# A two-layer gated attention and expert kernel: attention exponentials of the last two streams apart, identity transposes at the head, new orders of issue

**Trace summary.** The page is one execution under the profiler, slowest core; times in us unless marked ns, Lnnn a source line. Parts: engine busy times, 40 slices in busy tenths (PEclk is TensorE's granted clock), DMA queues, the critical chain, the costliest instruction groups (busy, mean ns, idle before and its releaser), DMA issues.

```text
span 211.4 us, 3700 instructions
## 1 busy us (share of the span) xinstructions
PE 201.4 (95%) x1101; PEld 167.2 (79%) x1101; DVE 165.9 (78%) x545; ACT 168.0 (79%) x406; POOL 93.9 (44%) x140
## 2 busy tenths in 40 slices
PE   8999999999999988969999999969999999999993
PEld 8687888998999767857888888758877888888882
DVE  2657867988899998789698998837878768776874
ACT  3697996887874878788658999898988788999990
POOL 4655899989995783110035853971230300000000
PEclk9999999999999999999999999999999999999999
DMA  4786420132240000000005200300000422410001
GB/s 129 200 188 197 113 74 0 54 93 82 78 139 10 2 0 5 0 0 3 0 31 194 83 0 0 99 0 3 0 0 0 131 71 79 125 48 2 0 3 50
DMA packets 15353, 12.07 MB, mean 57 GB/s; under 512 B 1694, under 2 KB 12246, under 8 KB 15334
## 3 DMA queue, kind: packets, MB, share of 16 engines
q1 hardware_dynamic: 15334, 11.84, 19.2%
HBM read 11.28 MB, written 0.56 MB: 56 GB/s over the span
## 4 chain that ended last, share of the span: by engine, by line
PE 80%; DVE 9%; ACT 6%; issue 3%; ACTq 0%; DVEq 0%
PE PS L1497 19%; PE PS L1202 9%; PE PS L1204 8%; PE PS L1203 8%; PE PS L1328 5%; PE PS L1303 4%; PE PS L1197 4%; PE PS L1288 2%; PE PS L1320 2%; PE PS L1321 2%; PE PS L1209 2%; PE PS L1440 2%; PE PS L1338 2%; PE PS L1340 1%; PE PS L1339 1%
## 5 line engine op out<-in xcount | busy, mean ns | idle before, releaser
L1073 DVE TENSOR_TENSOR hl<-c_tok,hh 128x512 fp32r<-128x512 f32 x63 | 44.8, 713 | 16.5 <-ACT c_tok L732 15.6
L729 ACT ACTIVATE hh<-PS,vec 128x512 fp32r<-128x512 f32 x63 | 43.6, 692 | 10.5 <-PE PS L1204 6.3
L732 ACT ACTIVATE c_tok<-PS,vec 128x512 f32<-128x512 f32 x63 | 43.3, 688 | 0.0
L1202 PE MATMUL PS<-xh,w1h 128*128 128x512 f32 x64 | 26.0, 407 | 2.5 <-ACT c_tok L732 1.8
L498 POOL TENSOR_TENSOR rs<-ve,neg_half 128x2 f32<-128x2 f32 x12 | 10.3, 859 | 36.4 <-DVE ve L949 36.2
L1204 PE MATMUL PS<-xh,w1l 128*128 128x512 f32 x64 | 25.2, 394 | 0.0
L1203 PE MATMUL PS<-xl,w1h 128*128 128x512 f32 x64 | 25.1, 393 | 0.0
L1497 PE MATMUL PS<-hh,w2h 128*128 128x512 f32 x60 | 24.6, 410 | 0.0
L1497 PE MATMUL PS<-hh,w2l 128*128 128x512 f32 x60 | 23.9, 398 | 0.0
L1497 PE MATMUL PS<-hl,w2h 128*128 128x512 f32 x60 | 23.7, 394 | 0.0
L1202 PEld LDWEIGHTS PS<-xh,w1h 128*128 128x128 f32 x64 | 12.0, 188 | 5.4 <-ACT c_tok L732 2.0
(11 more groups left out here) (261 smaller groups left out, 550.8 us busy)
## 6 DMA issues: line engine op xcount, KB each, us to landing
wbc<-gates_dram SPq DMA_DIRECT2D x16, 256.0 KB, 3.5
w1r<-in_L_ffn_W SPq DMA_DIRECT2D x8, 256.0 KB, 2.7
w2r<-in_L_ffn_W SPq DMA_DIRECT2D x8, 256.0 KB, 2.8
x_tok<-in_x SPq DMA_DIRECT2D x2, 256.0 KB, 3.4
c_tok<-in_ctx SPq DMA_DIRECT2D x2, 256.0 KB, 3.7
late<-in_L_xattn_Wo SPq DMA_DIRECT2D x1, 512.0 KB, 6.0
wbc<-in_L_ffn_We SPq DMA_DIRECT2D x1, 512.0 KB, 6.1
out_x<-pn_tok SPq DMA_DIRECT2D x1, 256.0 KB, 3.9
```

Source lines behind the costliest of these rows:

```text
L729: act.activation(hh[n % NH][:, :], up_bank(n), ACT.Gelu, bias=b)
L732: act.activation(hx[n % 2], up_bank(n), ACT.Gelu, bias=b).then_inc(gelu_ready, 1)
L1073: dve.tensor_tensor(hl[n % NH][:, :], hx[n % 2], hh[n % NH][:, :].bitcast(f32), ALU.subtract).then_inc(hl_ready, 1)
L1202: pe.matmul(bank, xhi, whi, start=True, stop=False)
```

**Starting point.**

- time, median of 3 runs: 213.15 us (213.02 to 213.46)
- time of the profiled execution: 213.29 us
- its span in the profile: 211.4 us
- TensorE matmuls (PE), busy: 201.4 us, 95%
- VectorE (DVE), busy: 165.9 us, 78%
- ScalarE (ACT), busy: 168.0 us, 79%
- GpSimd (POOL), busy: 93.9 us, 44%
- granted TensorE clock, mean: 1.0

**Reference program.**

```python
x = x + tanh(g_xattn[0]) * L0_xattn(layernorm(x), ctx, ...)   # 3 rounds of slot attention with a GRU cell
x = x + tanh(g_ffn[0])   * L0_ffn(layernorm(x), ...)          # 8 experts, top 2, linear
x = x + tanh(g_xattn[1]) * L1_xattn(layernorm(x), ctx, ctx, ...)
x = x + tanh(g_ffn[1])   * L1_ffn(layernorm(x), ...)

def L0_xattn(slots, P, ...):              # slots, P: (4, 256, 128)
    Pn = rmsnorm(P, input_norm_w); k = Pn @ Wk.T; v = Pn @ Wv.T
    for _ in range(3):
        q = rmsnorm(slots, slot_norm_w) @ Wq.T
        attn = softmax(einsum('bkd,bmd->bkm', q, k) * 128 ** -0.5, axis=-2)
        attn = attn / (sum(attn, axis=-1, keepdims=True) + 1e-6)
        slots = gru_cell(einsum('bkm,bmd->bkd', attn, v), slots, ...)
    return slots

def L1_xattn(query, key, value, ...):     # one head of 64, the context tiled 16 times into Wo
    q, k, v = query @ Wq + bq, key @ Wk + bk, value @ Wv + bv
    attn = softmax(einsum('bqd,bkd->bqk', q, k) / 8, axis=-1)
    return tile(einsum('bqk,bkd->bqd', attn, v), (1, 1, 16)) @ Wo + bo

def L1_ffn(x, ...):                       # 1024 tokens, D 128, hidden 512, 8 experts, all of them computed
    logits = x @ Wr + br                  # softmax over the top 2, zero elsewhere -> weights
    h = gelu(einsum('td,edh->eth', x, W1) + b1[:, None, :])      # exact gelu
    return einsum('etd,te->td', einsum('eth,ehd->etd', h, W2) + b2[:, None, :], weights)
```

**Modification.** Only the order and the head change; the arithmetic of the result stays. On ScalarE `attn_exps(2)` and `attn_exps(3)` stood back to back between gelu 19 and gelu 20; now gelus 19, 20 and 21 stand between them, so that the exponentials' table and the gelus' table are each loaded twice there instead of once. On TensorE `weight_columns(2)` and `attend(2)` come ahead of `weight_columns(3)` and `attend(3)`. The 9 blank products at the head, which needed only a cleared tile, and the one further on, become 14 transposes of the identity, which wait for the identity. All four engines' lists get another order: the rounds of slot attention, the experts, the norms, the last half and the tail. `load_gelu` (the first load of the gelus' table) moves ahead of `normalise(0, 3)` and `reset_gate(2, 3)`.

```diff
@@ -70,7 +70,6 @@
 
         ident = sb("ident", [P, P])
         center = sb("center", [P, P + 1])
-        blank = sb("blank", [P, P])
         neg_half = sb("neg_half", [P, NT])
         inv_d = sb("inv_d", [P, 1])
         gelu_col = sb("gelu_col", [P, 1])
...
-        WARM = 9
+        WARM = 14
...
-            squares(3, 3); query_columns(0); hidden(3, 3); exps(2, 3); slot_values(2, 3); rstd_rows(3, 3)
-            normalise(1, 2); attn_exps(0); query_columns(1); weight_columns(0); exps(3, 3); attn_exps(1)
-            slot_values(3, 3); update_columns(2, 3); weight_columns(1); update_columns(3, 3); normalise(0, 3)
-            reset_gate(2, 3); load_gelu(); normalise(1, 3); reset_gate(3, 3); norm_high(0, 3); norm_high(1, 3)
-            update_gate(2, 3); candidate(2, 3); update_gate(3, 3); candidate(3, 3)
-            for n in range(0, 4):
...
+            normalise(0, 2); rstd_rows(2, 3); squares(3, 3); query_columns(0); exps(2, 3); hidden(3, 3)
+            rstd_rows(3, 3); slot_values(2, 3); normalise(1, 2); attn_exps(0); query_columns(1); exps(3, 3)
+            weight_columns(0); slot_values(3, 3); attn_exps(1); weight_columns(1); update_columns(2, 3)
+            update_columns(3, 3); load_gelu(); normalise(0, 3); reset_gate(2, 3); reset_gate(3, 3); norm_high(0, 3)
+            normalise(1, 3); update_gate(3, 3); norm_high(1, 3); candidate(3, 3); update_gate(2, 3); candidate(2, 3)
+            gelu(0); gelu(1); router_tanh(0); gelu(2); attn_keys(2); gelu(3); norm_high(2, 1); attn_keys(3)
+            for n in range(4, 7):
                 gelu(n)
-            attn_keys(2); router_tanh(0); gelu(4); attn_keys(3); norm_high(2, 1); gelu(5); gelu(6); norm_high(3, 1)
-            route_tanh(2); gelu(7); gelu(8); route_tanh(3); scale_experts(2, 0); gelu(9); scale_experts(3, 0)
-            gelu(10); scale_experts(2, 1); gelu(11); gelu(12); scale_experts(3, 1)
-            for n in range(13, 16):
+            route_tanh(2); norm_high(3, 1); gelu(7); gelu(8); scale_experts(2, 0); gelu(9); route_tanh(3)
+            scale_experts(2, 1); gelu(10); scale_experts(3, 0); gelu(11); scale_experts(3, 1)
+            for n in range(12, 15):
                 gelu(n)
-            normalise(2, 2); gelu(16); query_columns(2); gelu(17); normalise(3, 2); query_columns(3); gelu(18)
-            gelu(19); attn_exps(2); attn_exps(3); gelu(20); weight_columns(3); gelu(21); gelu(22); weight_columns(2)
-            for n in range(23, 27):
+            normalise(2, 2); gelu(15); query_columns(2); gelu(16); normalise(3, 2); gelu(17); gelu(18)
+            query_columns(3); attn_exps(2); gelu(19); gelu(20); weight_columns(2); gelu(21); attn_exps(3); gelu(22)
+            weight_columns(3)
+            for n in range(23, 28):
                 gelu(n)
-            normalise(3, 3); gelu(27); normalise(2, 3); norm_high(3, 3); gelu(28); norm_high(2, 3)
+            normalise(2, 3); normalise(3, 3); gelu(28); norm_high(2, 3); norm_high(3, 3)
             for n in range(29, 32):
                 gelu(n)
...
-            dve.memset(blank[:, :], 0.0).then_inc(blank_ready, 1)
...
-            gelu_low(58); add_output(13); gelu_low(59); gelu_low(60); gate_output(14); gelu_low(61); add_output(14)
-            gelu_low(62); gelu_low_half(0); gelu_low_half(1); add_sum(1); last_output(0); last_output(1)
...
+            add_output(13); gelu_low(60); gate_output(14); gelu_low(61); add_output(14); gelu_low(62)
+            gelu_low_half(0); gelu_low_half(1); last_output(0); add_sum(1); last_output(1); store_sum(0, 1)
+            store_sum(1, 1)
...
-            def warm_up(n):
-
-                for _ in range(n):
-                    pe.matmul(PS[:, 3, 0:P], blank[:, :], blank[:, :], start=True, stop=True)
+            def warm_up():
+
+                for _ in range(WARM // MT):
+                    transposes(PS[:, 3, :], lambda j: ident[:, :], MT)
...
-            pe.wait_ge(blank_ready, 1)
-            warm_up(WARM)
             pe.wait_ge(id_ready, 1)
-            context_columns(0); vec_a_(); slot_query_keys(); warm_up(1); state_transposes(); input_transposes(); slot_keys(0)
...
-            norm_columns(0, 2); hidden(3, 3); mean_squares(3, 3); attn_scores(0); rstd_rows(3, 3); scores(3, 3)
-            updates(2, 3); norm_columns(1, 2); weight_columns(0); attn_scores(1); attend(0); state_gates(3, 3)
-            update_columns(2, 3); weight_columns(1); updates(3, 3); attend(1); update_columns(3, 3)
-            update_gates(2, 3); candidate(2, 3); update_gates(3, 3); norm_columns(0, 3); norm_columns(1, 3)
-            candidate(3, 3); up(0); router(0); up(1); slot_tokens(2); up(2); attn_keys(2); slot_tokens(3); down(0)
-            router_tokens(0); up(3); down(1); up(4); attn_values(2); down(2); up(5); attn_keys(3); attn_values(3)
-            down(3); gate_columns(0); norm_columns(2, 1); up(6); norm_columns(3, 1); down(4); route_logits(2)
-            experts(2, 0, 0); up(7); down(5); up(8); down(6); route_logits(3); experts(2, 0, 1); experts(3, 0, 0)
-            experts(3, 0, 1); up(9); down(7); up(10); experts(2, 1, 0); down(8); experts(2, 1, 1); up(11); down(9)
-            experts(3, 1, 0); up(12); experts(3, 1, 1); down(10)
-            for n in range(13, 17):
+            warm_up()
+            context_columns(0); vec_a_(); slot_query_keys(); state_transposes(); slot_keys(0); first_columns(0)
...
+            experts(1, 1, 1); scores(2, 3); norm_columns(0, 2); hidden(3, 3); mean_squares(3, 3); state_gates(2, 3)
+            attn_scores(0); rstd_rows(3, 3); scores(3, 3); state_gates(3, 3); norm_columns(1, 2); updates(2, 3)
+            weight_columns(0); attn_scores(1); attend(0); updates(3, 3); weight_columns(1); update_columns(2, 3)
+            update_columns(3, 3); attend(1); update_gates(2, 3); update_gates(3, 3); candidate(2, 3)
+            norm_columns(0, 3); candidate(3, 3); norm_columns(1, 3); up(0); router(0); up(1); slot_tokens(2); up(2)
+            router_tokens(0); slot_tokens(3); attn_keys(3); down(0); attn_keys(2); up(3); down(1); attn_values(2)
+            attn_values(3); norm_columns(2, 1); up(4); gate_columns(0); down(2); norm_columns(3, 1); up(5); down(3)
+            up(6); route_logits(2); down(4); up(7); experts(2, 0, 0); down(5); up(8); route_logits(3)
+            experts(2, 0, 1); down(6); up(9); experts(2, 1, 0); experts(2, 1, 1); down(7); experts(3, 0, 0); up(10)
+            experts(3, 0, 1); down(8); up(11); experts(3, 1, 0); experts(3, 1, 1); down(9)
+            for n in range(12, 16):
                 up(n)
                 down(n - LAG)
-            norm_columns(2, 2); up(17); down(15); up(18); attn_scores(2); norm_columns(3, 2); down(16); up(19)
-            attn_scores(3); down(17); up(20); down(18); up(21); down(19); weight_columns(2); weight_columns(3); up(22)
-            attend(3); down(20); up(23); down(21); attend(2)
-            for n in range(24, 28):
+            norm_columns(2, 2); up(16); down(14); up(17); down(15); up(18); attn_scores(2); norm_columns(3, 2)
+            down(16); up(19); attn_scores(3); down(17); up(20); weight_columns(2); down(18); up(21); down(19)
+            attend(2); up(22); down(20); up(23); weight_columns(3); down(21); up(24); attend(3); down(22)
+            for n in range(25, 29):
                 up(n)
                 down(n - LAG)
...
-            sum_tokens(1); down(62); down_half(0); down_half(1); last_tokens(0, 1); last_tokens(1, 1)
+            down(62); down_half(0); sum_tokens(1); down_half(1); last_tokens(0, 1); last_tokens(1, 1)
```

More of the change, by code:

```diff
@@ L552, in _ @@
+            add_output(1); norm_rstd(2, 2); sum_experts(3, 1); norm_rstd(3, 2); add_output(2); split_down(6)
+            add_output(3); split_up(7); split_down(7); add_output(4); norm_rstd(2, 3); norm_rstd(3, 3); add_output(5)
             add_output(6)
@@ L1169, in _ @@
-            for n in range(20, 23):
-                gelu_low(n)
-            add_attention(3); norm_stats(3, 3); gelu_low(23); add_attention(2); norm_offset(3, 3); gelu_low(24)
-            norm_stats(2, 3); gelu_low(25); norm_offset(2, 3); normalise_odd(3, 3); normalise_odd(2, 3); gelu_low(26)
-            gate_output(5); gelu_low(27); norm_low(3, 3); norm_low(2, 3); gelu_low(28); gelu_low(29); router_bias(1)
-            gelu_low(30); router_top(1); gelu_low(31); router_gates(1); gelu_low(32); gelu_low(33); gate_columns(1)
@@ L1175, in _ @@
-            gate_output(6); gelu_low(34); gate_output(7)
-            for n in range(35, 38):
+            first_stats(1); context_norm(0); context_ms(1); scale_scores(0, 1); first_norm(2); row_inverse(0, 1)
+            first_norm(3); scale_scores(1, 1); value_gates_low(); scale_updates(0, 1); row_inverse(1, 1)
+            update_low(0, 1); scale_updates(1, 1); query_columns(); reset_state(0, 1); candidate(0, 1)
+            update_low(1, 1); keep_slots(0, 1); new_part(0, 1); attn_bias(); new_slots(0, 1); reset_state(1, 1)
@@ new lines, in _ @@
+            for n in range(18, 22):
```

(35 more changed lines are left out.)

176 lines of the change are left out of this document (83 added, 93 removed).

**Forecast.** The prediction took TensorE to bound the kernel (busy 201.4 of 211.4 us). From 213.15 us it added 1.6 for the exponentials, took off 0.3 for the head and 0.9 for the new order: 213.5 us, range 211.6 to 215.3.

**Effect.** The edit cost 2.4% of the run time.

The changed kernel took 218.48 us (median of 3 runs, 217.70 to 218.66) where the kernel before took 213.15: a ratio of 1.024, 95% interval 1.021 to 1.027, slower by 5.3 us. The profiled execution took 218.66 us, its span 216.8.

A forecast was written before the change was run, and what follows sets the result against it.

The forecast's parts named there:

- Slightly slower: Whole kernel: the likeliest outcome, 213.5 us in a range of 211.6 to 215.3; chance of slower 0.45.
- the second visit of the exponentials: Streams 2 and 3, gelu 18 to 22: two visits of 3.5 us each, TensorE waits 3.4 us instead of 1.8, +1.6 us.
- That TensorE bounds the kernel: Whole kernel: TensorE sets the time, being busy for 201.4 of 211.4 us.
- the sum: Whole kernel: 213.15 + 1.6 (exponentials) - 0.3 (head) - 0.9 (new order) = 213.5 us.
- The new order was to win 0.9 us from 60 to 97 us: Reordered iterations: can only win TensorE's idle 3.4 us from 60 to 97 us; estimated at -0.9 us.
- The head was to give 0.3 us: Kernel start: 14 identity transposes replace 9 blank products, the tenth goes; waits for loads take most of it, -0.3 us.
- The way to the other side: New order fills half the idle from 60 to 97 us, products cover the second visit: 211.8 us; faster by over 0.2%: 0.38.

**Why the prediction was wrong.**

**The outcome.** Forecast were 213.5 us and a range up to 215.3; measured were 218.48 against 213.15, +5.3 us. "Slightly slower" had the direction right, but it rested on the price of the second visit of the exponentials, which is the smaller part of the loss.

**The main cause** is the new order of the steps ahead of the last layer's first product, together with what it does to TensorE's clock. In the profiled execution that product starts 1.75 us late, and the products right behind it run at the lower clock level for about 3 us, which costs 1.4 us more: 3.2 of the 5.4 us of added span. The new order up to that product, with the old one behind it, took 216.61 us against 212.99. The second cause is the new order behind it: alone it took 215.45 us, +2.5. In times without a fall of the clock or a late rise the two halves cost 2.5 us each, and add up to the changed kernel's lowest execution (+4.6) within 0.4 us.

**That TensorE bounds the kernel** held, and more strictly than the sum made use of. With the new order put only between 56 and 78 us, the first product of the last layer was 3.55 us late, and so was the last one. There is no slack behind it that takes back a delay from the rounds of slot attention: whatever the order loses there counts in full.

**The new order was to win 0.9 us from 60 to 97 us: this step failed, in sign.** It rested on the idle time of TensorE in that window (3.4 us of 37), as if a new order could only fill it. Idle time is a bound on what an order can win, and none on what it can lose. TensorE lost 1.75 us up to the first product of the last layer. One cause is a meeting of VectorE and GpSimd: the new order laid a VectorE step on 2 columns beside a GpSimd product over 512 columns, and it took 1.17 us in place of 0.28, ending as the product ended. With three GpSimd splits moved away the step took 0.17 us and VectorE ran 1.0 us earlier up to 82.5 us; there one of the moved steps held up another VectorE step (0.55 us in place of 0.16), and 0.6 us of the gain arrived at the first product. By the Trainium skill, "SBUF — State Buffer", section "SBUF: two separate sides", the two engines share a pair of ports as an exclusive lock for a whole instruction, where the VectorE operation runs in a two-port mode or has two SBUF inputs; the traces agree, with 1.17, 1.09, 1.33 and 1.28 us for four such steps that take 0.17 to 0.29 us by themselves, while the statistics of a norm kept their 0.48 and 0.25 us beside the same kind of product. The new order from 56 to 78 us in the old kernel met it twice and cost 3.8 us, more than in the changed kernel. What makes the other 0.7 us of the changed kernel's 1.75 wasn't isolated. With the splits moved VectorE is on time at 76 us and 0.85 us late at 81.5, so that part arises behind 76 us; the new order from 78 us to the first product, alone, made it only 0.3 us late.

**The clock was not in the sum at all.** Just ahead of the first product the new order makes TensorE stand for 0.37, 0.49 and 1.02 us within 3 us (0.26 and 0.75 us before), and in the profiled execution the granted clock then falls: 0.69 from 97 to 102 us, products 0.43 us apart instead of 0.23. The new order between 78 us and that product, alone, left eight of ten executions at 213.14 to 213.45 us and brought two to 214.68 and 215.18 us. With the waits of the changed kernel filled by 12 transposes the profiled execution had products 0.23 us apart from the first on and ended 1.1 us sooner, the transposes' 0.25 us included, and none of its six executions had a mean clock under 0.996; 10 of 20 executions of kernels with these waits had 0.988 to 0.992. Its median still rose to 219.06 us: four of the six lay 1.6 us above the other two without a fall. That has the size of a late rise at the head, told next, but those four were not profiled.

**The head was to give 0.3 us: nothing clear of noise came.** The head alone took 213.10 us against 213.09. Its profiled execution runs 0.13 us ahead at the first product of the last layer, but two kernels with the old head ran 0.19 and 0.28 us ahead there. What it brought was a late rise to the full clock in some executions. Two profiled executions, both with the new head and the new order up to the first product, had their two products on the context at 1.91 us where the changed kernel's own had 1.02; the full clock came at 10.6 and 10.3 us instead of by 4.7, and the first product was 3.60 and 3.44 us late instead of 1.75. With the new head alone one of ten executions fits that (214.64 us with a mean clock of 0.998) and one more may (214.97 with 0.991, which fits a fall as well). The changed kernel's profiled execution has no late rise, so its 5.4 us do not contain it. The Trainium skill, "TensorE: Matmul & The Clock Gate", section "What's actually happening", says that the number of slow matmuls at the start differs from run to run of one kernel; the traces agree, with the full clock by 4.7 us in one execution and at 10.3 and 10.6 us in two others whose lists are the same up to there.

**The second visit of the exponentials was to cost 1.6 us: about right, in part by luck.** The new order of that stretch alone cost 1.96 us (215.05 against 213.09), and 1.2 us in the changed kernel. The waits came nearly as replayed at two places: 0.72 us at the first visit (0.7 forecast) and 1.32 for the gelu behind the second visit (1.5). The other two were less: 0.23 us for the exponentials of stream 3 (0.6), and none for the weights of stream 2 (0.6). With 0.20 us for a gelu's low part that is 2.5 us of idle where 3.4 were forecast, so by the forecast's own reckoning the loss should have been 0.7 us. It was larger because a pause costs TensorE about 0.17 us more, start to start, than the idle time shown, and for some 0.6 us more that were not traced. By starts, the stretch lost 4.6 us to pauses where the kernel before lost 2.8. Waits set too long and a cost left out made up for each other.

The price of a table load, 1.28 us, held at each of the four loads, and the first exponential starts 0.01 us behind its load (135.56 behind 134.27 + 1.28). The Trainium skill, "ScalarE: Activation LUTs", section "What ACT_TABLE_LOAD costs", gives 1.28 us for the load, as here, and about twice that for a whole switch with its drain; no drain is seen between these rows, and the measurement decides.

**The 0.8 us around units 33 to 40 of the last layer were missed.** The order moved a VectorE step of the router's gates beside a GpSimd addition (1.28 us in place of 0.18), and TensorE waited 0.65 us for the gates. That reading explains the wait and not the loss: with the pair taken apart, the step took 0.17 us and the wait was gone, but TensorE stood 0.7 us longer for VectorE's low parts of the gelus, and the stretch still lost 0.9 us. In that order VectorE had itself stood 0.76 us for TensorE ahead of those low parts. Which order of these steps would lose nothing is open.

**The way to the other side** that the prediction gave doesn't come to its 211.8 us: half of the 3.4 us filled, the second visit free and 0.3 us for the head give 213.15 - 1.7 - 0.3 = 211.2 us, below its own range. No run came near it.

**What to carry to other kernels.**

Idle time of the bounding engine in a stretch says how much a new order may win there, never that it can't lose; where that engine has no slack behind the stretch, price a reordered list by its risks too, and compare the starts of a fixed sequence of instructions before and after, which shows each loss and its place. A loss found in one stretch between old lists need not be the loss that this stretch makes among new ones (3.55 us alone, where the whole new order had 1.75). Before moving steps within the engines' lists, look for VectorE steps that work on SBUF tiles only and would land beside long GpSimd instructions, and for waits of half a microsecond and more bunched on TensorE: here the first turned 0.2 us into 1.2, and the second brought the clock to its lower level for the products behind them in about half of the executions. When such a pair is taken apart, look where the moved step lands: it met another VectorE step in both trials here. Read a pause by starts rather than by the idle column, and where single executions lie in groups 1.5 us apart, look at the granted clock of each, and at the head in a profile of each group, before the medians are compared.

**What the hardware showed beyond expectation.**

- Executions of one kernel lie 0.8 to 1.9 us apart with TensorE's clock. One kind is a fall to the lower level behind bunched waits: 2 of 10 executions with the new order from 78 us to the first product, 2 of 3 of the changed kernel. The other is a late rise at the head, profiled twice, both times with identity transposes there; with the mean clock alone it can't be seen (0.992 in an execution with a fall and a late rise, 0.992 in one with a fall only).
- A VectorE step on a tile of 128x2 elements, 0.17 us by itself, took 1.17 us beside a GpSimd product over 128x512; one on 128x128 took 1.33 us and one on 128x32 took 1.28. In each case the step ended within 0.1 us of the GpSimd instruction, so what counted was how much of the other's instruction was left, and not the size of the held-up step.
